# Product-key lookup with a shorter compare table, and attention denominators inverted before they are spread

## The edit

Three parts. First, the compare table: the 50 candidates are laid out anew, 20 whose position allows any of the 16 ranks (`EARLY`) ahead of 30 that can hold only ranks 8 to 15 (`LATE`). ScalarE spreads the first 20 codes over 16 ranks and the other 30 over 8, in two instructions per pair of heads in place of one; VectorE XORs them apart and takes the minimum by a new tree of halvings. `cs` keeps its old layout, `ci` has the new one and is built by GpSimd in 11 additions in place of 7. Second, the denominators: TensorE gives 16 rows, one per head (`Kc`, 16 columns), ScalarE copies 16 x 125, VectorE inverts 16 x 125 (`invert`), and four more matmuls with a 16-row matrix `Eh` spread the inverses over the partitions (`spread`), from where VectorE multiplies out of PSUM. Third, VectorE's order: `apply_weights` and `onehots` now come behind the sort of head 1, where they stood ahead of it.

```diff
@@ -29,6 +29,10 @@
     OFF = [sum(ROWS[:i]) for i in range(TK)]
     C = sum(ROWS)
     PAIRS = ((0, 1), (1, 2), (2, 3), (3, 4), (4, 5), (5, 8), (8, 16))
+    EARLY = ((0, 1, 0, 8), (1, 2, 0, 4), (2, 4, 0, 2), (4, 8, 0, 1))
+    LATE = ((0, 1, 8, 16), (1, 2, 4, 8), (2, 3, 2, 5), (3, 4, 2, 4), (4, 5, 1, 3), (5, 8, 1, 2), (8, 16, 0, 1))
+    CE = sum((i1 - i0) * (j1 - j0) for i0, i1, j0, j1 in EARLY)
+    CL = sum((i1 - i0) * (j1 - j0) for i0, i1, j0, j1 in LATE)
     GC = 6
     GC_SHIFT = 10
     GC_INVERSE = -(-2 ** GC_SHIFT // GC)
...
@@ -99,7 +104,8 @@
         rows = arena[:, 21736:26344].bitcast(BF16).rearrange("p (u c) -> p u c", u=GC)
         D1 = arena[:, 26344:27496].bitcast(BF16).rearrange("p (s u n) -> p s u n", s=RING, u=GC)
         icol = arena[:, 27496:27496 + NC + GROUPS_MAX * GC].bitcast(U32)
-        Kb = arena[:, 27832:28344].rearrange("p (g c) -> p g c", g=4)
+        Eh = arena[0:16, 27832:28344].rearrange("p (g c) -> p g c", g=4)
+        Kc = arena[:, 18336:18400].rearrange("p (g h) -> p g h", g=4)
         bq3 = arena[0:65, 28344:29368].bitcast(BF16)
 
         wmem = side[:, 2548:3752]
...
@@ -115,8 +121,8 @@
 
         qh = arena[0:T, 0:2048]
         sc = arena[0:T, 2048:6144].rearrange("p (h f e) -> p h f e", h=H, f=2)
-        cirep = arena[0:T, 6144:9344].bitcast(I16).rearrange("p (h c r) -> p h c r", h=H, r=TK)
-        found = cirep
+        early = arena[0:T, 6144:7424].bitcast(I16).rearrange("p (h c r) -> p h c r", h=H, r=TK)
+        late = arena[0:T, 7424:8384].bitcast(I16).rearrange("p (h c r) -> p h c r", h=H, r=TK // 2)
         Lh_flat = arena[:, 9344:13440].bitcast(F16)
         Lh = Lh_flat.rearrange("p (a q t) -> p a q t", a=2, t=64)
         iotaL = arena[:, 13440:15488].bitcast(F16).rearrange("p (q t) -> p q t", t=64)
...
@@ -434,12 +445,14 @@
             def index_sums(i):
                 pool.wait_ge(topif_ready, i + 1)
                 a, b = topif[:, 0, :, :], topif[:, 1, :, :]
-                for i0, i1 in PAIRS:
-                    n, m = ROWS[i0], i1 - i0
-                    o = ci[:, :, OFF[i0]:OFF[i0] + m * n].rearrange("p h (i j) -> p h i j", j=n)
+                at = 0
+                for i0, i1, j0, j1 in EARLY + LATE:
+                    n, m = j1 - j0, i1 - i0
+                    o = ci[:, :, at:at + m * n].rearrange("p h (i j) -> p h i j", j=n)
+                    at += m * n
                     last = nc.gpsimd.tensor_tensor(
                         o, a[:, :, i0:i1].unsqueeze(3).to_broadcast([T, H, m, n]),
-                        b[:, :, 0:n].unsqueeze(2).to_broadcast([T, H, m, n]), ALU.add)
+                        b[:, :, j0:j1].unsqueeze(2).to_broadcast([T, H, m, n]), ALU.add)
                 last.then_inc(ci_ready, 1)
 
             def add_keys(i):
...
@@ -572,8 +585,8 @@
 
             def denominators_out(m, bank=7):
                 act.wait_ge(den_ps, m + 1)
-                act.wait_ge(x1_ready, m + 1)
-                nc.scalar.activation(den, ps[:, bank, 0:4 * T].rearrange("p (g t) -> p g t", g=4), ACT.Copy,
+                act.wait_ge(den_spread, m)
+                nc.scalar.activation(den, ps[0:16, bank, 0:T], ACT.Copy,
                                      bias=EPS_DEN).then_inc(den_out, 1)
 
             def projection_out(m, bank=7):
...
@@ -630,8 +643,9 @@
                 if q == 0:
                     act.wait_ge(ci_ready, i + 1)
                 a = slice(2 * q, 2 * q + 2)
-                nc.scalar.activation(cirep[:, a, :, :], ci[:, a, :].unsqueeze(3).to_broadcast([T, 2, C, TK]), ACT.Copy)\
-                    .then_inc(cirep_ready, 1)
+                nc.scalar.activation(early[:, a, :, :], ci[:, a, 0:CE].unsqueeze(3).to_broadcast([T, 2, CE, TK]), ACT.Copy)
+                nc.scalar.activation(late[:, a, :, :], ci[:, a, CE:C].unsqueeze(3).to_broadcast([T, 2, CL, TK // 2]),
+                                     ACT.Copy).then_inc(cirep_ready, 1)
 
             def finish(p):
                 act.wait_ge(out_ps, p + 1)
...
@@ -871,12 +885,15 @@
                 nc.vector.scalar_tensor_tensor(out=out, in0=gnn, scalar=0.0, in1=xm, op0=ALU.max, op1=ALU.add)\
                     .then_inc(mean_out, 1)
 
-            def attend(m, need, done):
+            def invert(m):
                 dve.wait_ge(den_out, m + 1)
+                nc.vector.reciprocal(den, den).then_inc(inverted, 1)
+
+            def attend(m, bank=7):
+                dve.wait_ge(den_spread, m + 1)
                 dve.wait_ge(q_loaded, m * 16 + 16)
-                k = done(nc.vector.reciprocal(den, den))
-                need(k)
-                nc.vector.tensor_tensor(pin, qm, den, ALU.mult).then_inc(pin_ready, 1)
+                nc.vector.tensor_tensor(pin, qm, ps[:, bank, 0:4 * T].rearrange("p (g t) -> p g t", g=4), ALU.mult)\
+                    .then_inc(pin_ready, 1)
 
             def sum_up(m, need, done):
                 dve.wait_ge(proj_out, m + 2)
...
@@ -981,18 +998,30 @@
                 for half in range(2):
                     g = slice(4 * half, 4 * half + 4)
                     dve.wait_ge(cirep_ready, i * 4 + (2 * half + 2))
-                    k = done(nc.vector.tensor_tensor(found[:, g, :, :], cirep[:, g, :, :],
-                                                     place[:, g, :].unsqueeze(2).to_broadcast([T, 4, C, TK]),
+                    nc.vector.tensor_tensor(late[:, g, :, :], late[:, g, :, :],
+                                            place[:, g, TK // 2:TK].unsqueeze(2).to_broadcast([T, 4, CL, TK // 2]),
+                                            ALU.bitwise_xor)
+                    k = done(nc.vector.tensor_tensor(early[:, g, :, :], early[:, g, :, :],
+                                                     place[:, g, :].unsqueeze(2).to_broadcast([T, 4, CE, TK]),
                                                      ALU.bitwise_xor))
                 need(k)
-                for w, m in ((25, 25), (12, 12), (6, 6), (3, 3), (1, 1)):
-                    k = done(nc.vector.tensor_tensor(found[:, :, 0:w, :], found[:, :, 0:w, :], found[:, :, w:w + m, :],
+                k = done(nc.vector.tensor_tensor(late[:, :, 0:10, :], late[:, :, 0:10, :], late[:, :, 20:30, :], ALU.min))
+                done(nc.vector.tensor_tensor(early[:, :, 0:10, :], early[:, :, 0:10, :], early[:, :, 10:20, :],
+                                                       ALU.min))
+                need(k)
+                k = done(nc.vector.tensor_tensor(late[:, :, 0:10, :], late[:, :, 0:10, :], late[:, :, 10:20, :], ALU.min))
+                need(k)
+                k = done(nc.vector.tensor_tensor(early[:, :, 0:10, TK // 2:TK], early[:, :, 0:10, TK // 2:TK],
+                                                 late[:, :, 0:10, :], ALU.min))
+                need(k)
+                for w in (5, 2):
+                    k = done(nc.vector.tensor_tensor(early[:, :, 0:w, :], early[:, :, 0:w, :], early[:, :, w:2 * w, :],
                                                      ALU.min))
                     need(k)
-                k = done(nc.vector.tensor_tensor(found[:, :, 0, :], found[:, :, 0, :], found[:, :, 2, :], ALU.min))
-                need(k)
-                k_fi = done(nc.vector.tensor_tensor(fi.rearrange("p (h r) -> p h r", h=H), found[:, :, 0, :],
-                                                    found[:, :, 24, :], ALU.min))
+                k = done(nc.vector.tensor_tensor(early[:, :, 0, :], early[:, :, 0, :], early[:, :, 4, :], ALU.min))
+                need(k)
+                k_fi = done(nc.vector.tensor_tensor(fi.rearrange("p (h r) -> p h r", h=H), early[:, :, 0, :],
+                                                    early[:, :, 1, :], ALU.min))
                 dve.wait_ge(exp_out, i + 1)
                 k = done(nc.vector.tensor_reduce(esum[:, :], fs, AX.X, ALU.add))
                 need(k)
...
@@ -1003,7 +1032,8 @@
                 if n is not None:
                     sort_scores(n, 0)
                     norms_out(n)
-
+                if ahead is not None:
+                    invert(ahead)
                 dve.wait_ge(wh_ready, i + 1)
                 k = done(nc.vector.tensor_copy(lo_i[:, 0, :], ps[:, 5, 128:128 + TP]))
                 k_w = done(nc.vector.scalar_tensor_tensor(
...
@@ -1030,7 +1060,7 @@
                 last.then_inc(onehot3, 1)
                 if ahead is not None:
                     add_neighbours(ahead, need, done)
-                    attend(ahead, need, done)
+                    attend(ahead)
 
             def apply_weights(p):
                 dve.wait_ge(W_ps, p + 1)
...
@@ -1101,22 +1131,25 @@
                 dve.wait_ge(ksum_ps, 1)
                 nc.vector.tensor_copy(ksum[:, :], ps[:, 3, 0:4]).then_inc(attn_ready, 1)
                 dve.wait_ge(attn_ready, 1)
-                nc.vector.tensor_tensor(Kb[:, :, :], ksum[:, :].unsqueeze(2).to_broadcast([128, 4, 128]),
-                                        bmask[:, :].unsqueeze(1).to_broadcast([128, 4, 128]), ALU.mult)\
```

(49 more changed lines are left out.)

## What the kernel has to compute

```python
xn = layernorm(x)
x  = x + graph_layer(xn, edges) + linear_attention(xn)          # per head: (q @ KV) / (q @ ksum + EPS)
x  = x + ffn(layernorm(x))

# linear_attention, 16 heads of 32 channels
proj_input = vk_q[..., :-1] / (vk_q[..., -1:] + EPS)

# ffn: product-key lookup, 8 heads, K = 16
sc0, ix0 = top_k(s0, 16); sc1, ix1 = top_k(s1, 16)               # of 256 scores each
cs = sc0[..., :, None] + sc1[..., None, :]                       # pairs
ci = ix0[..., :, None] + ix1[..., None, :]
fs, pos = top_k(cs, 16)
fi = take_along_axis(ci, pos)                                    # the expert of each of the 16 ranks
out = einsum(gelu(h @ down[fi]) * softmax(fs), up[fi])
```

## Baseline

| what | value |
|---|---|
| median of 3 runs | 1040.42 us |
| the profiled execution, its own time | 1040.17 us |
| its span in the profile | 1038.3 us |
| TensorE (PE) matmul busy | 849.0 us, 82% |
| VectorE (DVE) busy | 805.3 us, 78% |
| GpSimd (POOL) busy | 416.6 us, 40% |
| ScalarE (ACT) busy | 313.5 us, 30% |
| chain that ended last, by engine | DVE 36%, PE 34%, issue 14%, DMA 6%, POOL 5% |

### Profiler output for the unedited kernel

One profiled execution on the slowest core, in us unless ns is written; L12 is line 12 of the kernel. 1 busy time (PEld: TensorE's weight loads), 2 busy tenths in 40 slices (PEclk: granted clock), 3 DMA queues, 4 the chain that ended last, 5 costly groups with the idle time before them and its releaser, 6 DMA issues.

```text
span 1038.3 us, 14043 instructions
## 1 busy us (share of the span) xinstructions
PE 849.0 (82%) x3971; PEld 510.7 (49%) x3971; DVE 805.3 (78%) x2688; ACT 313.5 (30%) x635; POOL 416.6 (40%) x491
## 2 busy tenths in 40 slices
PE   2899898999798979789879789889789887692505
PEld 1444555655464645545555555555455455462303
DVE  4796362010779378999999989989989999999992
ACT  1233100001144532432523512612522525244020
POOL 2453354543232564554553554453554522221000
PEclk9999999999999998989889889889889888795656
DMA  9733745656420234324334333243243200000000
GB/s 215 243 129 126 252 138 186 209 175 210 131 92 1 92 95 137 124 84 148 120 84 151 94 112 111 92 122 102 92 121 102 92 1 10 1 11 1 11 0 10
DMA packets 30016, 109.65 MB, mean 106 GB/s; under 512 B 4056, under 2 KB 7500, under 8 KB 28532
## 3 DMA queue, kind: packets, MB, share of 16 engines
q0 software_dynamic: 14400, 70.79, 21.9%
q1 hardware_dynamic: 14494, 37.09, 11.0%
q10 hardware_dynamic: 1046, 0.87, 0.4%
HBM read 94.65 MB, written 14.08 MB: 105 GB/s over the span
## 4 chain that ended last, share of the span: by engine, by line
DVE 36%; PE 34%; issue 14%; DMA 6%; POOL 5%; POOLq 1%; ACT 1%; DVEq 1%; ACTq 0%
PE ps L1177 8%; PE ps L1310 7%; DVE arena L929 5%; DVE side L928 5%; PE ps L1409 4%; DVE side L924 4%; DVE side L933 4%; DVE side L936 3%; DMA arena<-planes,islot 3%; POOL arena L392 3%; PE ps L1208 3%; PE ps L1263 2%; PE ps L1243 2%; DVE GT L1042 2%; DVE arena L989 2%
## 5 line engine op out<-in xcount | busy, mean ns | idle before, releaser
L392 POOL DMA_INDIRECT arena<-planes,islot x180 | 202.0, 1122 | 96.8 <-issue 44.9
L1310 PE MATMUL ps<-wbig,yT 128*125 128x512 f32 x320 | 151.8, 619 | 2.6 <-ACT yT L586 2.6
L1208 PE MATMUL ps<-arena 128*128 128x512 bf16 x540 | 132.6, 384 | 0.0
L1345 PE MATMUL ps<-knT,side 128*125 128x256 f32 x320 | 90.7, 433 | 18.7 <-ACT side L607 18.1
L1310 PEld LDWEIGHTS ps<-wbig,yT 128*125 128x125 f32 x320 | 61.1, 197 | 73.2 <-issue 69.9
L1409 PE MATMUL ps<-arena 128*128 128x32 f16 x630 | 61.9, 286 | 40.8 <-issue 33.0
L1345 PEld LDWEIGHTS ps<-knT,side 128*125 128x125 f32 x320 | 66.8, 215 | 38.5 <-ACT side L607 21.1
L1409 PEld LDWEIGHTS ps<-arena 128*128 128x128 f16 x630 | 61.0, 236 | 46.7 <-issue 38.5
L855 DVE TENSOR_TENSOR arena<-iotaN,ecol 128x768 f16 x30 | 31.1, 1077 | 61.9 <-PE ps L1208 47.1
L617 ACT ACTIVATE arena<-ps 125x512 f32<-125x512 f32 x80 | 46.8, 595 | 98.5 <-PE ps L1345 89.7
L1177 PE MATMUL ps<-wbig,arena 128*125 128x512 f32 x160 | 72.8, 608 | 3.6 <-issue 2.0
(11 more groups left out here) (215 smaller groups left out, 1572.8 us busy)
## 6 DMA issues: line engine op xcount, KB each, us to landing
wbig<-in_w_ffn SPq DMA_DIRECT2D x5, 1024.0 KB, 12.7
wbig<-in_w_first SPq DMA_DIRECT2D x4, 1024.0 KB, 18.6
planes<-arena SPq DMA_DIRECT2D x10, 375.0 KB
arena<-planes,islot POOLq DMA_INDIRECT x180, 4.8
x_kept<-arena SPq DMA_DIRECT2D x10, 250.0 KB
arena<-R_kept SPq DMA_DIRECT2D x10, 250.0 KB
arena<-x_kept SPq DMA_DIRECT2D x10, 250.0 KB
arena<-q_kept SPq DMA_DIRECT2D x10, 250.0 KB, 9.9
```

Of the source, the lines that this page charges most:

```text
L392: nc.gpsimd.indirect_dma_start(rows[:, u, :], None, planes[:, :], bass.IndirectOffsetOnAxis(ap=islot[:, s, u:u + 1], axis=0)).then_inc(row ...
L1208: last = nc.tensor.matmul(ps[:, 7, :], d_ap, rows[:, u, D * j:D * j + D], start=False, stop=False, skip_group_check=True)
L1310: nc.tensor.matmul(ps[0:T, j % 2, :], yT[:, k, :], WqT[:, j, k, :], start=(k == 0), stop=False)
L1345: last = nc.tensor.matmul(ps[0:T, 3 + h, NK * f:NK * f + NK], vT[:, f, h, :], knT[:, f, :], start=True, stop=True)
```

## On the chip

The edit saved 3.9% of the run time.

The kernel after takes 998.71 us, the median of four runs (996.17 to 1002.92), against 1040.63 us before: a ratio of 0.961 (95% interval 0.956 to 0.965). The profiled execution took 1002.92 us, with a span of 1001.1 us. VectorE's busy time fell from 805.3 to 755.1 us; TensorE's stayed where it was, 849.0 and 850.8 us, and the chain that ended last now has more of TensorE (37%) than of VectorE (35%).

What follows compares the result with a forecast made beforehand. VectorE bounds the iterations, TensorE close behind. Of about 45 us saved (20 XOR and minima, 24.5 reciprocal), about 33 arrive: 21 to 24.5 in seven full iterations, 6 in the last three, 4 in the start; 1007 us, range 994 to 1024.

Steps and rivals of the forecast that it cites:

- VectorE's stream sets the iterations: In the iterations VectorE is the bound, busy 39.65 of 40 us; time taken from its stream counts until TensorE limits.
- The reciprocal gives 2.45 us per tile: Inverting 125 instead of 500 elements per partition cuts 3273 ns to about 0.82 us, 24.5 us over 10 tiles.
- the sort covers the wait for the weights: In the iterations, the sort put ahead of adding the expert weights covers VectorE's 0.66 us wait for them.
- XOR and minima give 2.0 us per tile: On VectorE, XOR gives about 0.9 us and the tree of minima about 1.1 us, 20 us over 10 tiles.
- TensorE takes back 1 to 1.5 us per full iteration: VectorE, 4.5 us faster per iteration, catches up with TensorE at the query norms; only 3 to 3.5 us arrive.
- The start gives 4 us: In the serial start, which holds 3 of 10 tiles' reciprocals, 4 us of the savings arrive.
- The ways to be slower: Invert-spread-multiply stalls VectorE and late weights delay TensorE's scores by a sort: 6 us in seven iterations, 1045 us; slower 0.04.

## Review

### Why the prediction was right, and which of its steps missed

**The main cause.** VectorE sets the pace of the pipelined iterations (39.65 of 40 us busy in a middle window before the change, 39.20 after). Over the five full iterations 28.4 us went, and 26.0 of them are busy time of VectorE (353.3 to 327.3 us). The change takes instructions out of its stream, and the order of its work was changed so that they do not turn into waiting. A full iteration fell from 74.2 to 68.5 us, mean of five. In one of them the reciprocal gave 2.36 us, XOR and minima 1.30, the wait for the expert weights 0.40, and two untouched instructions, which GpSimd's multiplication no longer lengthened, 1.67 (0.85 the normalization, in every iteration; 0.82 the one-hots, in three of the five). The whole went from 1040.6 to 998.7 us (0.961).

**The parts are not additive.** With the compare table alone the kernel took 1017.7 us (0.977). With the new denominators alone it took 1046.0 us (1.005, half a percent slower): the reciprocal stood in a stretch in which VectorE was waiting for TensorE's expert weights anyway, and the wait grew from 0.6 to 3.9 us. With only VectorE's order changed, one more sort ahead of weighting the experts, it took 1034.3 us (0.993). With new denominators and new order together it took 1024.2 us (0.985), some 13 us better than the product of the two. The table's 0.977 times 0.985 is 0.963, within the interval of the measured 0.961. So the reordering is what turned the shorter reciprocal into time.

**The forecast** was about 33 us less, 1007 us, range 994 to 1024. 998.7 us lies in it, and the direction was right. Step by step:

- *VectorE's stream sets the iterations.* Right for the most part: the compare table alone, which takes work from VectorE's stream in the iterations and shortens ScalarE's spreading, took 24 us off. Not right between the one-hots and the expert weights in the old order: there 3.3 us less work on VectorE became 3.3 us more waiting.
- *The reciprocal gives 2.45 us per tile.* Right: 3273 ns became 918, 2.36 us. That it counts in the iterations was right only with the new order, which the prediction said in half a sentence (the sort covers the wait for the weights). The Trainium skill says in "VectorE: DVE Perf Modes", section "First, the fixed hardware budget", that the reciprocal is an iterative divide in the pipe. The trace agrees as far as lengths go: 500 elements per partition cost 3273 ns, while a multiplication of as many took 686.
- *XOR and minima give 2.0 us per tile.* Right where GpSimd leaves VectorE alone: 1.9 us in the late iterations (9.11 to 7.19 us, from the copy ahead of it to the last multiplication of the softmax, with all between). The XOR gave 0.69 of them, where 0.9 was reckoned, and the minima the rest. In the full iterations it was 1.3, since the first minimum of the 20 candidates takes 2.12 us beside GpSimd's multiplication and 0.82 without.
- *TensorE takes back 1 to 1.5 us per full iteration.* This step failed: 3 to 3.5 us per iteration were forecast and 5.7 came. The prediction took TensorE's lead of 3.6 us at the query norms for slack that VectorE would run into. VectorE used up most of the lead, 0.8 us are left, and never had to wait there; and a lead is used up once, while the iteration lost 5.7 us each time. It did not shrink by more because TensorE itself had waited for VectorE: it idled 3.45 us ahead of the expert weights until VectorE's one-hots came, so with VectorE faster it started sooner, and its idle time shrank to 0.43 us. It is the shorter compare table that uses the lead: with the table alone 0.5 to 1.1 us of it are left, while with new denominators and new order together it is still 3.4 to 3.8 us in the iterations in which VectorE hardly waited. TensorE also ran at a higher granted clock in the five full iterations, 0.93 against 0.88, and needed 319 us for them instead of 324, in spite of the four added matmuls:

```profile
441.00:812.00 371.00, 324.39 (x1597) 199.12 (x1596) 353.34 (x1242) 135.10 (x276) 183.31 (x211) 0.88 0.36 110
...
443.00:785.60 342.60, 319.09 (x1625) 196.26 (x1639) 327.33 (x1257) 127.47 (x296) 182.00 (x231) 0.93 0.39 119
```

  (The columns are window, length, busy time of TensorE, its weight loads, VectorE, ScalarE and GpSimd, then the granted clock; the first line is before, the second after.) Why the clock was higher was not tried, and how much would have been taken back at the lower one is not shown. That TensorE is close as a limit was true: with new denominators and new order but the old table, VectorE waited 1.7 us for the expert weights behind a stretch at a granted clock of 0.59.
- *Contention was left out.* Nothing in the sum allowed for VectorE and GpSimd holding each other up. It moved by accident of the schedule: 0.85 us less at the normalization, 0.82 less at the one-hots in three of the five full iterations, about 0.6 more at the minima (1.3 us against the 0.7 that the first minimum of the old tree lost). For the normalization it is shown: moved behind the first pair of candidate sorts in the kernel before, it fell from 1.40 to 0.53 us and the kernel from 1042.1 to 1036.6 us; in the kernel after, in its old place but with the multiplication behind it, it took 0.55. For the one-hots and the minimum it is read from the traces only. The Trainium skill, "SBUF — State Buffer", section "Who interferes with whom", says that VectorE and GpSimd share one pair of ports under an exclusive lock, and that whoever issues first keeps it for its whole instruction while the other waits. The trace agrees with the waiting: GpSimd's multiplication takes its usual 1.03 us, from 652.73 to 653.76, and the minimum ends at 654.44, 0.68 us later, of the 0.82 us that it takes without company. By the start times it does not agree with the order: the minimum begins at 652.32, 0.41 us ahead of the multiplication, and is the one that waits.
- *The start gives 4 us.* This step failed in its sign. From the first tile's multiply by the inverses to the end of its candidate sorts the kernel before needs 91.3 us and the kernel after 95.4. The rows show where the reciprocal's gain goes: the inverse is ready early, and the multiply waits for the spread, which stands behind the mixing matmuls in TensorE's queue. The first row is the multiply before, the second the multiply after, and the last two are the sum of the second tile, before and after, which waits for its projection:

```profile
270.05 0.68 DVE L879 TENSOR_TENSOR pin<-arena 128x500 f32<-128x500 f32 x1
...
273.59 0.68 DVE L895 TENSOR_TENSOR pin<-arena,ps 128x500 f32<-128x500 f32 x1 [2.38 <-PE ps L1340]
...
293.61 0.69 DVE L885 TENSOR_TENSOR x<-x,arena 125x512 f32<-125x512 f32 x1 [6.37 <-ACT arena L582]
...
300.14 0.69 DVE L902 TENSOR_TENSOR x<-x,arena 125x512 f32<-125x512 f32 x1 [12.67 <-ACT arena L595]
```

  That wait grew from 6.37 to 12.67 us. The slower start belongs to the new denominators: from the first normalization to the same end it is 82.3 to 84.1 us in the four kernels measured without them, and 85.6 to 87.4 in the four with them. What of their chain costs the time was not settled: with the transposes put ahead of the spread the stretch from the first multiply stayed at 95.4 us. The other 3.5 us by which the kernel after is late at the first multiply are not put down to the change, since that instant moves from run to run: with the normalization alone moved, which does not act there, it came 3.2 us late as well.

- *The ways to be slower.* Neither came. The late weights did not hold TensorE back (1034.3 us with only the order changed), and in the iterations VectorE never waits ahead of the multiply by the spread inverses: its waits there are the 2.38 and 2.82 us of two tiles in the start.

The two misses, about 2.5 us too little for each full iteration and 8 us too much for the start, have opposite signs. In the profiled pair the seven full iterations gave 38.8 us, where 21 to 24.5 were forecast, the last three, with the end, gave 6.1, where 6 were, and the start took 7.7 more, where 4 less were. So the total came nearer than its steps, and that part is luck.

### What to carry to other kernels

Work taken from the busiest engine is only gained if that engine does not wait in the same stretch: look at what ends the next idle time behind it, and if it is another engine's result, put independent work there in the same change. Another engine's lead at a meeting point is not what can be gained in each iteration. It can be used up once, and it does not shrink by all that you gain if the leading engine waited for yours a little earlier; look for that wait (here 3.45 us, and 0.43 after) before counting the lead as a limit. When an untouched instruction changes its length between two traces, see what ran beside it before explaining anything else.

### What the runs showed of the hardware

- A VectorE instruction of 125x512 f32 (scalar subtract and multiply) takes 0.53 us with no work of GpSimd beside it, 0.55 beside three small GpSimd additions (125x16 and 125x24), and 1.40 beside GpSimd's 128x500 f32 multiplication of 1.02 us; an int16 minimum of 125x1280 takes 0.82 alone and 2.12 beside that multiplication.
- GpSimd loses as well: its multiplication takes 1.02 us beside VectorE's candidate sorts, and 1.76 us in the kernel before where VectorE's XOR ran beside it, which kept its 1.82 us:

```profile
666.17 1.76 POOL L428 TENSOR_TENSOR side<-side 128x500 f32<-128x500 f32 x1
```

- A reciprocal's time goes by the elements of one partition: 125x8 took 203 ns, 16x125 took 918 and 128x500 took 3273, between the last two 6.3 ns for each further element.
